# Score products of the last attention on alternating halves of the array's rows

## The diff under test

A score product contracts over one head's 64 partitions instead of 128, so it uses the upper or the lower half of the array's rows. The three products of a unit, and the units one after the other, take the two halves in turn (`side = (u + j) % 2`). For that each pair's queries and keys are kept once as projected and once with the two heads' halves swapped; four DMAs a pair copy the swapped form, and TensorE waits for them before the pair's first unit. The zero halves of the keys go, and with them the two half-wide copies of the keys, which become one. The other products between the units are placed anew: queries and keys are projected in units of their own, the nine products of the values are spread over units 0 to 36, and the turning of the next sequence's rows moves from units 50 to 52 to units 41, 46 and 51. The products of queries and keys on GpSimd become one operation a pair.

```diff
-        qt = k.sb("qt", [128, 2, 3, PART])
-        kz = k.sb("kz", [128, 2, 2, 3, PART])
+        qt = k.sb("qt", [128, 2, 2, 3, PART])
+        kt = k.sb("kt", [128, 2, 2, 3, PART])
...
-        PROJECT_AT = (5, 8, 11)
-        KEEP_AT = PROJECT_AT
-        TAIL_AT = 14
-        NORM_AT = 2 * PER + 2
-        TURN_AT = tuple(2 * PER + 14 + g for g in range(3))
+        QUERIES_AT = (1, 6, 11)
+        KEYS_AT = (2, 7, 12)
+        DIAGONAL_AT = 16
+        VALUES_AT = (0, 5, 10, 15, 18, 23, 28, 33, 36)
+        TURN_AT = (41, 46, 51)
+        NORM_AT = 22
+
+        def sooner(at, u):
+
+            return sum(a < u for a in at)
...
-        def project(pe, of, p, r, j):
-
-            if 3 * r + j >= 1:
-                pe.wait_ge(s_qt, 3 * r + j)
+        def project_queries(pe, of, p, n, j):
+
+            if n >= 1:
+                pe.wait_ge(s_qt, n)
             at = HEADS * C * j + 128 * p
             for a, (mine, theirs) in enumerate(PASSES):
                 last = pe.matmul(ps_p[:, 0, 0:PART], w_qk[:, theirs, at:at + 128], xt[:, of, 0, mine], start=a == 0, stop=a == 2)
             last.then_inc(s_pq, 1)
-            if 3 * r + j >= 1:
-                pe.wait_ge(s_kt, 3 * r + j)
+
+        def project_keys(pe, of, p, n, j):
+
+            if n >= 1:
+                pe.wait_ge(s_kt, n)
+            at = HEADS * C * j + 128 * p
             for a, (mine, theirs) in enumerate(PASSES):
                 last = pe.matmul(ps_p[:, 1, 0:PART], w_qk[:, theirs, at:at + 128], xt[:, of, 1, mine], start=a == 0, stop=a == 2)
             last.then_inc(s_pk, 1)
 
-        def keep_queries(act, p, r, j):
-            act.wait_ge(s_pq, 3 * r + j + 1)
-            act.activation(qt[:, p % 2, j, :], ps_p[:, 0, 0:PART], ACT.Identity, bias=b_qk[:, j, p % 4:p % 4 + 1]).then_inc(s_qt, 1)
-
-        def keep_keys(act, p, r, j):
-            act.wait_ge(s_pk, 3 * r + j + 1)
-            bias = b_qk[:, j, p % 4:p % 4 + 1]
-            act.activation(kz[0:64, p % 2, 0, j, :], ps_p[0:64, 1, 0:PART], ACT.Identity, bias=bias[0:64])
-            act.activation(kz[64:128, p % 2, 1, j, :], ps_p[64:128, 1, 0:PART], ACT.Identity, bias=bias[64:128]).then_inc(s_kt, 1)
+        def keep_queries(act, p, n, j):
+            act.wait_ge(s_pq, n + 1)
+            act.activation(qt[:, p % 2, 0, j, :], ps_p[:, 0, 0:PART], ACT.Identity, bias=b_qk[:, j, p % 4:p % 4 + 1]).then_inc(s_qt, 1)
+
+        def keep_keys(act, p, n, j):
+            act.wait_ge(s_pk, n + 1)
+            act.activation(kt[:, p % 2, 0, j, :], ps_p[:, 1, 0:PART], ACT.Identity, bias=b_qk[:, j, p % 4:p % 4 + 1]).then_inc(s_kt, 1)
+
+        def swap_halves(sp, p, n):
+
+            sp.wait_ge(s_qt, 3 * (n + 1))
+            for hh in range(2):
+                sp.dma_start(qt[C * hh:C * hh + C, p % 2, 1], qt[C - C * hh:2 * C - C * hh, p % 2, 0]).then_inc(s_sw, 16)
+            sp.wait_ge(s_kt, 3 * (n + 1))
+            for hh in range(2):
+                sp.dma_start(kt[C * hh:C * hh + C, p % 2, 1], kt[C - C * hh:2 * C - C * hh, p % 2, 0]).then_inc(s_sw, 16)
...
+                swap_halves(sp, 0, 0)
+                sp.wait_ge(s_sw, 64)
...
-                    if before:
-                        store(sp, b - 1)
+                    for p in range(4 if more else 3):
+                        if p == 2 and before:
+                            store(sp, b - 1)
+                        swap_halves(sp, p + 1, p)
+                    sp.wait_ge(s_sw, 64 * (4 if more else 3))
...
-                        if u % PER in KEEP_AT and projected(p):
-                            if u % PER == KEEP_AT[0] and p >= 1:
+                        if projected(p):
+                            if u % PER == QUERIES_AT[0] and p >= 1:
 
                                 act.wait_ge(s_s, PER * p)
                                 act.wait_ge(s_prod, p)
-                            keep_queries(act, p + 1, p, KEEP_AT.index(u % PER))
-                            keep_keys(act, p + 1, p, KEEP_AT.index(u % PER))
+                            if u % PER in QUERIES_AT:
+                                j = QUERIES_AT.index(u % PER)
+                                keep_queries(act, p + 1, 3 * p + j, j)
+                            if u % PER in KEYS_AT:
+                                j = KEYS_AT.index(u % PER)
+                                keep_keys(act, p + 1, 3 * p + j, j)
...
-                        if before and TAIL_AT <= u < TAIL_AT + NT:
-                            weigh(dve, u - TAIL_AT)
+                        if before and u in VALUES_AT:
+                            weigh(dve, VALUES_AT.index(u))
...
-                        q2 = qt[:].rearrange("p a j n -> p a (j n)")
-                        k2 = kz[:].rearrange("p a z j n -> p a z (j n)")
-                        chain(pool.tensor_tensor(prod[0:64, p % 2], q2[0:64, p % 2], k2[0:64, p % 2, 0], ALU.mult))
-                        pool.tensor_tensor(prod[64:128, p % 2], q2[64:128, p % 2], k2[64:128, p % 2, 1], ALU.mult).then_inc(s_prod, 1)
+                        q2 = qt[:, p % 2, 0].rearrange("p j n -> p (j n)")
+                        k2 = kt[:, p % 2, 0].rearrange("p j n -> p (j n)")
+                        pool.tensor_tensor(prod[:, p % 2], q2, k2, ALU.mult).then_inc(s_prod, 1)
...
+                    def guard(u):
+
+                        if before:
+                            pe.wait_ge(s_ya, sooner(VALUES_AT, u))
+                        if more and sooner(TURN_AT, u):
+                            pe.wait_ge(s_xt, sooner(TURN_AT, u))
+                        pairs = 4 if more else 3
+                        made = min(3 * pairs, 3 * (u // PER) + sooner(KEYS_AT, u % PER))
+                        if made:
+                            pe.wait_ge(s_kt, made)
+
                     for u, (p, hh, t) in enumerate(units):
                         n = WID[t % 3]
-                        if before and u == TAIL_AT + NT:
-                            pe.wait_ge(s_ya, NT)
-                        if u % PER in PROJECT_AT and projected(p):
+                        if projected(p):
                             half_, pair = projected(p)
-                            if p == 3 and u % PER == PROJECT_AT[0]:
+                            if p == 3 and u % PER == QUERIES_AT[0]:
                                 pe.wait_ge(s_xt, 3)
-                            project(pe, half_, pair, p, PROJECT_AT.index(u % PER))
-                        if before and TAIL_AT <= u < TAIL_AT + NT:
-                            if u == TAIL_AT:
-                                pe.wait_ge(s_kt, 3)
-                            values(pe, to, u - TAIL_AT)
+                            if u % PER in QUERIES_AT:
+                                j = QUERIES_AT.index(u % PER)
+                                project_queries(pe, half_, pair, 3 * p + j, j)
+                            if u % PER in KEYS_AT:
+                                j = KEYS_AT.index(u % PER)
+                                guard(u)
+                                project_keys(pe, half_, pair, 3 * p + j, j)
+                        if before and u in VALUES_AT:
+                            guard(u)
+                            values(pe, to, VALUES_AT.index(u))
                         if more and u in TURN_AT:
-                            if u == TURN_AT[0]:
-                                pe.wait_ge(s_kt, 9)
+                            guard(u)
                             turn(pe, TURN_AT.index(u))
-                        if u % PER == 16:
+                        if u % PER == DIAGONAL_AT:
                             diagonal(p)
                         if u % PER == 0 and p:
                             pe.wait_ge(s_qt, 3 * p)
                             pe.wait_ge(s_kt, 3 * p)
+                            pe.wait_ge(s_sw, 64 * p)
                         if u >= 2:
                             pe.wait_ge(s_sc, u - 1)
                         for j in range(3):
+                            side = (u + j) % 2
+                            rows, copy = slice(C * side, C * side + C), 0 if side == hh else 1
                             last = pe.matmul(ps_s[0:n, u % 2, j, 0:PART],
-                                             kz[:, p % 2, hh, t // 3, 128 * (t % 3):128 * (t % 3) + n],
-                                             qt[:, p % 2, j, :], start=True, stop=True)
+                                             kt[rows, p % 2, copy, t // 3, 128 * (t % 3):128 * (t % 3) + n],
+                                             qt[rows, p % 2, copy, j, :], start=True, stop=True)
                         last.then_inc(s_s, 1)
```

More of the change, by code:

```diff
@@ L2355, in l1_attention @@
         s_kt = k.sem("keys_kept")
+        s_sw = k.sem("halves_swapped")
         s_s = k.sem("scores")
@@ L2383, in _ @@
                 chain(pool.memset(half[64:128, 1:2], 1.0))
-                chain(pool.memset(kz[64:128, :, 0], 0.0))
-                chain(pool.memset(kz[0:64, :, 1], 0.0))
                 chain(pool.memset(x[:], 0.0))
```

(22 more changed lines are left out.)

## The computation

```python
def _L1_attn_ref(x, Wqkv, bqkv, W0, b0):
    import jax, jax.numpy as jnp
    import numpy as np
    B, N, D, H = (4, 256, 64, 8)
    b, n, d = x.shape
    h = Wqkv.shape[1] // (3 * d)
    qkv = x @ Wqkv + bqkv
    q, k, v = jnp.reshape(qkv, (3, b, n, d, h))
    score = jnp.einsum('bnqh,btqh->bnth', q, k) * d ** (-0.5)
    attn = jax.nn.softmax(score, axis=1)
    av = jnp.einsum('bnnh,bnqh->bnqh', attn, v)
    out = av.reshape(b, n, d * h) @ W0 + b0
    return out
    # called as
    h = h + _L1_attn_ref(_layernorm(h, axis=-1), L1_attn_Wqkv, L1_attn_bqkv, L1_attn_W0, L1_attn_b0)
```

## Baseline

| | |
|---|---|
| median of three runs | 13493.92 us (13491.96 to 13518.09) |
| the profiled execution's own time | 13497.81 us |
| its span in the profile | 13496.0 us |
| TensorE products busy | 9294.6 us (69%) |
| VectorE busy | 9115.5 us (68%) |
| ScalarE busy | 6906.4 us (51%) |
| GpSimd busy | 3762.2 us (28%) |
| stretch of the second attention's score products | 9613 to 12382 us |

### One profiled run, no edit

One profiled execution on the slowest core, in us unless ns is written; L12 is line 12 of the kernel. 1 busy time (PEld: TensorE's weight loads), 2 busy tenths in 40 slices (PEclk: granted clock), 3 DMA queues, 4 the chain that ended last, 5 costly groups with the idle time before them and its releaser, 6 DMA issues. The chain is left out here.

```text
span 13496.0 us, 166156 instructions
## 1 busy us (share of the span) xinstructions
PE 9294.6 (69%) x55802; PEld 5827.8 (43%) x55802; DVE 9115.5 (68%) x15996; ACT 6906.4 (51%) x12024; POOL 3762.2 (28%) x7640
## 2 busy tenths in 40 slices
PE   4555543444544543669998899555699999997777
PEld 4555532333332333334444444454455555554333
DVE  5666637999999998456666666466566666665566
ACT  0010016988888988115555555211366666665444
POOL 6777702322322322420000000111122222222333
PEclk8887855555555555559999999655799999998888
DMA  2333200000000000332222222111000000000433
GB/s 89 97 97 95 87 5 4 3 4 3 3 4 3 3 3 3 86 67 39 36 39 36 37 38 35 31 35 31 12 5 4 6 6 6 6 6 14 82 73 74
DMA packets 490276, 439.76 MB, mean 33 GB/s; under 512 B 335985, under 2 KB 398103, under 8 KB 487143
## 3 DMA queue, kind: packets, MB, share of 16 engines
q1 hardware_dynamic: 440263, 296.62, 10.6%
q0 software_dynamic: 49312, 134.45, 3.3%
HBM read 347.07 MB, written 83.80 MB: 32 GB/s over the span
## 5 line engine op out<-in xcount | busy, mean ns | idle before, releaser
L1190 ACT ACTIVATE cs_junk_a<-cs_s,cs_cand 128x1056 bf16<-128x1056 f32 (+1 forms) x2080 | 2408.9, 1158 | 353.7 <-PEq L54 213.4
L2730 PE MATMUL es_ps_s<-es_qt,es_kz 128*128 128x352 f32 (+1 forms) x6912 | 2218.0, 476 | 95.0 <-issue 50.8
L2644 DVE TENSOR_SCALAR_CACHE_REDUCE es_sc<-es_ps_s 128x1056 f32<-128x1056 f32 (+1 forms) x1152 | 1445.3, 1256 | 995.7 <-PE es_ps_s L2730 995.1
L1137 DVE TENSOR_SCALAR_CACHE_REDUCE cs_junk_d<-cs_s,cs_cand 128x1056 bf16<-128x1056 f32 x1664 | 2082.8, 1306 | 42.6 <-issue 25.0
L1896 ACT ACTIVATE ds_pt<-ds_ps 128x512 f32<-128x512 f32 (+2 forms) x2624 | 1418.7, 567 | 1090.9 <-PE ds_ps L1815 710.1
L1685 DVE TENSOR_REDUCE ds_mx<-ds_ps 128x2 f32<-128x1024 f32 (+3 forms) x1536 | 1422.3, 954 | 664.6 <-PE ds_ps L1654 489.0
L2620 ACT ACTIVATE es_ex<-es_sc,es_nmax 128x1056 bf16<-128x1056 f32 (+1 forms) x1152 | 1352.9, 1174 | 973.7 <-DVE es_sc L2644 969.0
L2730 PEld LDWEIGHTS es_ps_s<-es_qt,es_kz 128*128 128x128 f32 (+1 forms) x6912 | 1284.1, 188 | 878.7 <-issue 179.4
L362 POOL DMA_INDIRECT as_g<-in_fmap,as_idx x1024 | 1205.3, 1177 | 436.2 <-issue 308.4
L1811 PE MATMUL ds_ps<-ds_q,ds_ky 99*128 99x512 bf16 (+4 forms) x5376 | 1024.4, 269 | 159.5 <-issue 108.5
L1037 PE MATMUL cs_ps_s<-cs_eye,cs_s 128*128 128x128 f32 (+1 forms) x1296 | 290.0, 404 | 929.6 <-ACT cs_s L1028 929.6
(11 more groups left out here) (503 smaller groups left out, 16804.3 us busy)
## 6 DMA issues: line engine op xcount, KB each, us to landing
fs_gb_all<-gates_t SPq DMA_DIRECT2D x96, 704.0 KB, 10.3
ds_q<-qk SPq DMA_DIRECT2D x384, 132.0 KB, 3.8
attended<-ds_ot SPq DMA_DIRECT2D x256, 70.1 KB
hs_ot<-attended SPq DMA_DIRECT2D x64, 280.5 KB
as_gq<-in_a_qfeat SPq DMA_DIRECT2D x16, 1024.0 KB
as_g<-in_fmap,as_idx POOLq DMA_INDIRECT x1024
ds_ky<-qk SPq DMA_DIRECT2D x384, 33.0 KB, 3.8
qk<-gs_hi SPq DMA_DIRECT2D x64, 165.0 KB, 2.1
```

The source lines that it names most:

```text
L1137: dve.tensor_scalar(junk_d[:, t], s[:, of, t], cand[:, of, t:t + 1], None, ALU.is_ge, ALU.add, accum_out=cnt[:, of, t:t + 1]).then_inc(s_c ...
L1190: act.activation(junk_a[0:n, t - ACT_TILES[0][0]], s[0:n, of, t], ACT.Sign, bias=cand[0:n, of, t:t + 1], scale=-1.0, accum_out=cnt[0:n, of ...
L2644: dve.tensor_scalar(sc[0:n, u % NB], ps_s[0:n, u % 2, :, 0:PART], -0.125, None, ALU.mult, ALU.min, accum_out=nmax[0:n, t, h:h + 1]).then_i ...
L2730: last = pe.matmul(ps_s[0:n, u % 2, j, 0:PART], kz[:, p % 2, hh, t // 3, 128 * (t % 3):128 * (t % 3) + n], qt[:, p % 2, j, :], start=True, ...
```

## Measured

New time over old: 0.9644, so faster.

The changed kernel takes 13019.72 us, the median of four runs (13008.55 to 13035.84), beside 13496.92 us for the kernel before, now of four runs as well. The ratio is 0.9644 with a 95% interval of 0.9628 to 0.9661: 477 us less. The profiled execution's span went from 13496.0 to 13009.2 us, 487 us less, and the stretch of the second attention, from its first score product to VectorE's last score pass, from 2770 to 2276 us, 494 us less. So all of it was gained there.

A forecast was written before the change was run, and what follows sets the result against it. The prediction took TensorE to bound the last attention; its work falls from 2603 to about 1750 us plus perhaps 100, giving a 2120 us stage. 13494 - 2768 + 2120 = about 12850 us, range 12620 to 13150.

The forecast's parts named there:

- TensorE bounded the stage: Last attention, 9614 to 12382 us: TensorE sets the time, busy 2603 of 2768 us; VectorE 1703, ScalarE 1787 us.
- The score time: Last attention's score products: passes on different array rows overlap, taking 1152 units from 2235 to about 1380 us.
- The changes between half and whole array: Last attention, TensorE: switching between half-array and whole-array products adds perhaps 100 us to its work.
- The two sets of PSUM banks: Last attention: two score buffers between three engines near 1700 to 1850 us prevent full overlap; no separate size given.
- The granted clock: Last attention: TensorE idling more may lower its clock and cost part of the gain; no size, only the range's upper end.
- The rival: Last attention: halves do not run at once, scores keep 2235 us, drains add about 100; 13600 us, chance 0.12 for slower.
- The swaps through DMA: Last attention: swapped copies by DMA have some five units to land and should stay hidden; no time added.

## Afterwards

### Why the prediction was right, and where its sum was off

The forecast was 12850 us, between 12620 and 13150, and faster; 13019.72 us were measured, so the direction and the range held. The gain was 477 us where 644 were forecast. Two errors met in this: the halves gave less than was forecast, and moving the other products, which the sum left out, gave some of it back. The range did not hang on that, since with the halves and the old places the kernel took 13109.62 us, still inside it.

**The main cause.** The two halves of the array work at the same time. With every other product in the new place, taking the score products from the whole array to alternating halves shortened the second attention from 2614 to 2276 us, 338 us; with the products in the old places, from 2770 to 2372 us, 398 us. The new places alone, with whole-array products, gave 156 us (13353.61 against 13506.94 us for the kernel), and on top of the alternation 96 us (2372 to 2276). So between two thirds and four fifths of the 494 us are the halves, and the rest is the placing. The single copy of the keys and the shorter work on GpSimd, which came with the halves, did not make it by themselves: they are there too when all products use one half, and at the full clock a unit directly after another then takes 1.775 us, as with the whole array.

**That TensorE bounded the stage** held: VectorE's score passes waited 995 us for TensorE over the stage before and 529 us after. The records show two products on two halves starting 6 ns apart. The Trainium skill says of this, in "TensorEngine Tiling (Array Packing)", section "Key Properties", that different tiles can execute weight loads and products in parallel; the traces here agree, with four loads of 0.18 us in 0.30 us.

**The score time was mis-sized**, the first term that was off. The prediction took three slots a unit, raised to 1.2 us because it thought the six weight loads would go one after another, 1380 us in all. The score products cover 1599 us of TensorE's time instead, and all its work 2073 us where 1850 were expected. The loads were no bound, since those of the two halves overlap; what costs is that three products don't share out evenly over two halves. A unit that stands between other products needs four slots, the first of them of 0.40 us, in which its weight loads start no earlier than its products, and three of 0.295 us. 607 of the 1152 units have another product before them. A stretch of the changed kernel and the same sequence of products with the whole array, both with a value, the queries and the keys between the scores:

```profile
start us, us, engine line op out<-in xcount [idle before <-releaser]
...
10523.12 0.82 PE L2540 MATMUL es_ps_p<-es_w_v,es_xt 128*128 128x512 bf16 x3
10523.78 0.38 PE L2541 MATMUL es_ps_p<-es_b_v,es_ones 65*128 65x512 bf16 x1
10524.09 1.45 PE L2771 MATMUL es_ps_s<-es_qt,es_kt 64*128 64x352 f32 x6
10525.47 0.62 PE L2502 MATMUL es_ps_p<-es_xt,es_w_qk 128*128 128x352 bf16 x3
10526.02 1.42 PE L2771 MATMUL es_ps_s<-es_qt,es_kt 64*96 64x352 f32 x6
10527.38 0.62 PE L2511 MATMUL es_ps_p<-es_xt,es_w_qk 128*128 128x352 bf16 x3
10527.93 2.43 PE L2771 MATMUL es_ps_s<-es_qt,es_kt 64*128 64x352 f32 x11
```

```profile
start us, us, engine line op out<-in xcount [idle before <-releaser]
...
10504.06 0.81 PE L2532 MATMUL es_ps_p<-es_w_v,es_xt 128*128 128x512 bf16 x3
10504.71 0.38 PE L2533 MATMUL es_ps_p<-es_b_v,es_ones 65*128 65x512 bf16 x1
10504.93 1.94 PE L2756 MATMUL es_ps_s<-es_qt,es_kz 128*128 128x352 f32 x6
10506.71 0.61 PE L2504 MATMUL es_ps_p<-es_xt,es_w_qk 128*128 128x352 bf16 x3
10507.15 1.94 PE L2756 MATMUL es_ps_s<-es_qt,es_kz 128*96 128x352 f32 x6
10508.93 0.61 PE L2513 MATMUL es_ps_p<-es_xt,es_w_qk 128*128 128x352 bf16 x3
10509.38 1.05 PE L2756 MATMUL es_ps_s<-es_qt,es_kz 128*128 128x352 f32 x3
```

From one group of scores to the next it is 1.93 us with halves (10524.09 to 10526.02) and 2.22 us with the whole array (10504.93 to 10507.15): only 0.29 us are gained where six slots against three promised 3 x 0.295 = 0.89 us.

**The changes between half and whole array** were taken at about 100 us. From the start of a unit's last pass over a projection to the start of the next unit's first it is 0.940 us with halves and 0.743 us with the whole array; 0.20 us for each of 607 places are about 120 us. The longer first slot, 0.10 us, comes on top: with all products on one half, where none run beside each other, a unit behind another product takes 2.52 us at the full clock, against 2.22 us with the whole array. These 0.30 us a unit are about 180 us, so the term was some 80 us short. The Trainium skill says in "TensorEngine Tiling (Array Packing)", section "Key Properties", that changing the tiling mode drains TensorE; these 0.30 us agree with that.

**The two sets of PSUM banks bound the units that follow each other directly.** The prediction named them as a reason why the engines would not overlap fully, without a size. Before, such a unit's first pass came 0.296 us after the last pass of the unit before, like any other pass, so TensorE did not wait there; now it waits until VectorE has read the set. VectorE's and TensorE's timelines from 10445.5 to 10451 us:

```profile
start us, us, engine line op out<-in xcount [idle before <-releaser]
...
10447.38 1.26 DVE L2669 TENSOR_SCALAR_CACHE_REDUCE es_sc<-es_ps_s 128x1056 f32<-128x1056 f32 x1 [0.67 <-PE es_ps_s L2771]
10448.56 0.08 DVE L2669 DVE_READ_ACCUMULATOR es_sc<-es_ps_s 128x1 f32 x1
10448.56 1.25 DVE L2669 TENSOR_SCALAR_CACHE_REDUCE es_sc<-es_ps_s 96x1056 f32<-96x1056 f32 x1
10449.74 0.08 DVE L2669 DVE_READ_ACCUMULATOR es_sc<-es_ps_s 96x1 f32 x1
10450.18 1.26 DVE L2669 TENSOR_SCALAR_CACHE_REDUCE es_sc<-es_ps_s 128x1056 f32<-128x1056 f32 x1 [0.37 <-PE es_ps_s L2771]
```

```profile
start us, us, engine line op out<-in xcount [idle before <-releaser]
...
10448.70 2.62 PE L2771 MATMUL es_ps_s<-es_qt,es_kt 64*128 64x352 f32 x12 [0.51 <-DVE es_sc L2669]
```

VectorE reads a set in 1.26 us, TensorE starts on it 0.06 us later, its products take 1.45 us to the end of the last, and VectorE follows 0.04 us behind: 2.80 us for two units, in steps of 1.18 us (VectorE back to back) and 1.62 us (VectorE waits). In 215 of 250 cases where two such units stand on end wholly at the full clock, the two took 2.75 to 2.85 us, and 305 of all 529 start within 0.1 us of the end of VectorE's read of their set. Units on end thus stay at 1.40 us each; the mean of all 529 from start to start was 1.42 us, against 1.80 us with the whole array in the same places, and that is about 200 of the 338 us. Neither VectorE's pace nor TensorE's slots alone is the bound there. A third set of banks was not tried.

**The placing was left out of the sum**, the second term that was off: the prediction gave nothing to the moves of the other products. They took 156 us off by themselves, most visibly in the units with a turning (258 to 171 us in 45 units, where three had stood on end and waited for one another, 15 of them with a diagonal as well) and in the clock (0.94 to 0.98).

**The granted clock** was named as what would cost part of the gain, because TensorE would idle more. It was 0.92 in the new stretch with TensorE 91% busy, against 0.98 and 96% with the same places and the whole array; 342 us lay at the lower level, against 116 us. In the changed kernel 28 units with another product before them lie almost wholly at the half clock and take 3.63 us instead of 1.93, and 35 others 1.92 instead of 1.18: some 75 us, by medians and without the units that lie there in part. So the cost was real, but idling cannot be all of its cause: with all products on one half TensorE was 98% busy and was granted 0.60.

The rival, that the halves would not run at once and the kernel would take 13600 us, fell with the records and with the 477 us. The swaps through DMA stayed hidden within a sequence: the list of waits names no DMA for TensorE. From TensorE's last score pass of a sequence to its first of the next it takes about 0.5 us more than in the kernel with the same places and the whole array (7.17 against 6.69 us, the commoner value of each).

### What to carry to other kernels

A contraction over half the partitions can have its products in pairs on the two halves of the rows, and the pairs then truly share the time; but count the slots of each uninterrupted group by the fuller half (three products of two passes each take four slots, not three), and add about 0.3 us for every other product that makes the array whole in between. Then look at who reads the result, and through how many buffers: here reading a set (1.26 us) and filling it again (1.45 us) made a round of 2.80 us for two units, so units on end came down from 1.78 to 1.40 us each and stayed there. And look at the steps and not at their median alone: steps of 1.18 and 1.62 us in turn have a median that looks like VectorE's own pace. And measure a new order of the work apart from the new operation it comes with: here it was worth a fifth to a third of the gain.

### What the hardware showed beyond what was expected

With all score products on one half of the rows at a time, TensorE was busy 98% of the stretch and was granted 0.60 of its clock, at the lower level of 1.2 GHz for about 80% of the time; the kernel took 15015.55 us, and all four runs lie between 14961 and 15128 us. With the same order of work and products over all 128 rows, half of them zeros, the clock was 0.98, and with the two halves in turn 0.92. The slices of TensorE's busy share and clock of the run on one half show the two beside each other, from slice 26 to 36:

```profile
PE   5555544444444446998998755699999999999687
...
PEclk8788655555555555999999855555665656656798
```

So here a TensorE that was hardly ever idle still fell to the lower level while its products used one half of the rows, and with rows of zeros in the other half it did not. Padding a half-height contraction with zeros, which looks like waste, took 11% less time in this kernel than the same products on one half (13353.61 against 15015.55 us); only both halves at once were faster still. In the kernel before, the clock also fell where TensorE waited: in 13 of 15 sequences 27% of the time around the turnings lay at the lower level, and none once they were spread out. What in the products decides the clock, these runs do not tell.
